# The beginning of a fused gated cross-attention and FP4 MLP block, laid out anew

**Profiler page.** How to read it: one execution, slowest core, us unless ns; L and a number is a source line. 1 busy time by engine, 2 the same in 40 slices (tenths; PEclk the granted TensorE clock), 3 DMA queues, 4 the chain that set the end, 5 groups by cost and what they waited for, 6 DMA issues and landing times.

```text
span 1149.7 us, 16714 instructions
## 1 busy us (share of the span) xinstructions
PE 1049.4 (91%) x5533; PEld 492.9 (43%) x5533; DVE 942.9 (82%) x1971; ACT 448.5 (39%) x746; POOL 565.6 (49%) x571
## 2 busy tenths in 40 slices
PE   5465899989999698899999999999999999999997
PEld 3131444434434233444444444444444444444443
DVE  3688888888988756799989989988989989989963
ACT  2333565564665452233333333333333333333331
POOL 4223768678569434345354354354454454444432
PEclk8777999999999898999999999999999999999998
DMA  6663557566677580333333333333342343333241
GB/s 230 221 217 94 119 168 180 139 177 153 173 193 163 149 229 8 101 88 87 89 82 75 89 87 70 89 91 71 84 96 71 80 96 75 82 90 81 69 88 44
DMA packets 227787, 131.91 MB, mean 115 GB/s; under 512 B 178840, under 2 KB 193952, under 8 KB 227488
## 3 DMA queue, kind: packets, MB, share of 16 engines
q1 hardware_dynamic: 226880, 130.33, 44.2%
q10 hardware_dynamic: 864, 1.05, 0.3%
HBM read 57.68 MB, written 19.66 MB: 67 GB/s over the span
## 4 chain that ended last, share of the span: by engine, by line
PE 70%; DVE 11%; DMA 5%; POOL 5%; issue 4%; ACT 3%; SPq 2%; ACTq 0%; DVEq 0%; POOLq 0%
PE bank L1470 39%; PE bank L1487 19%; PE bank L578 4%; PE bank L656 2%; DVE nm L932 2%; DVE w_maxima L998 2%; PE bank L642 2%; PE bank L630 1%; PE bank L595 1%; DMA x_after_attention<-xr 1%; POOL ohl L425 1%; DMA xr<-in_x_dram 1%; DVE xc L919 1%; POOL ql L421 1%; SPq L253 1%
## 5 line engine op out<-in xcount | busy, mean ns | idle before, releaser
L1470 PE MATMUL bank<-gate_up,qf 128*128 128x512 f16 (+1 forms) x2304 | 466.1, 364 | 8.1 <-DMA qf<-xhl 4.1
L1470 PEld LDWEIGHTS bank<-gate_up,qf 128*128 128x128 f16 x2304 | 226.4, 98 | 246.3 <-issue 10.2
L1487 PE MATMUL bank<-down_w,h_across 128*128 128x512 f16 x1056 | 235.9, 382 | 4.8 <-DMA h_across<-h_parts 4.8
L1420 POOL TENSOR_TENSOR h<-h,hsn 128x512 f32<-128x512 f32 (+1 forms) x96 | 93.2, 985 | 153.7 <-DVE hsn L1617 153.7
L1487 PEld LDWEIGHTS bank<-down_w,h_across 128*128 128x128 f16 x1056 | 104.0, 99 | 128.4 <-issue 9.0
L1535 ACT ACTIVATE bank<-h 128x512 f32<-128x512 f32 (+1 forms) x96 | 54.3, 566 | 236.5 <-DVE h L1591 236.5
L1428 POOL TENSOR_TENSOR h_parts<-h,h_parts 128x512 f16<-128x512 f32 (+1 forms) x96 | 101.9, 1075 | 0.0
L1572 DVE TENSOR_TENSOR h<-sg,bank 128x512 f32<-128x512 f32 (+1 forms) x96 | 61.0, 636 | 43.3 <-ACT sg L1518 43.3
L1526 ACT CAST h_parts<-h 128x512 f16<-128x512 f32 (+1 forms) x96 | 56.0, 583 | 102.5 <-POOL h L1420 102.5
L1262 POOL TENSOR_TENSOR xc<-xc,xs 128x512 f32<-128x512 f32 x32 | 33.9, 1058 | 114.5 <-DVE xc L1257 114.5
L630 PE MATMUL bank<-woh,ohl 128*128 128x512 f16 x256 | 82.0, 383 | 3.7 <-POOL ohl L425 3.4
(11 more groups left out here) (170 smaller groups left out, 1600.0 us busy)
## 6 DMA issues: line engine op xcount, KB each, us to landing
xc<-in_x_dram SPq DMA_DIRECT2D x8, 1024.0 KB, 5.2
qs<-qh SPq DMA_DIRECT2D x64, 128.0 KB
xr<-in_x_dram SPq DMA_DIRECT2D x8, 1024.0 KB, 5.3
x_after_attention<-xr SPq DMA_DIRECT2D x32, 256.0 KB, 3.1
xc<-x_after_attention SPq DMA_DIRECT2D x32, 256.0 KB, 2.9
yr<-x_after_attention SPq DMA_DIRECT2D x32, 256.0 KB, 2.9
out_dram<-yr SPq DMA_DIRECT2D x32, 256.0 KB, 2.0
qs<-ql SPq DMA_DIRECT2D x32, 128.0 KB
```

What stands on the lines that cost most here:

```text
L1420: g.tensor_tensor(blocks(hb[p][:, a:b]), blocks(hb[p][:, a:b]), per_block(hsn[:, a // BLK:b // BLK], WIDE[c] // BLK), ALU.mult).then_inc(s ...
L1470: m = mm(bank[GU_BANKS[c][half]][:, 0:WIDE[c]], xt[:, a, :], w[:, kt, col:col + WIDE[c]], start=n == 0, stop=n == 3 * KT - 1)
L1487: m = mm(bank[7][:], across(ft, h), w[:, ft, :], start=ft == 0 and n == 0, stop=ft == FT - 1 and n == 2)
```

**Old kernel.**

- time, median of 3 (range): 1154.78 us (1153.94 to 1154.97)
- the profiled execution: time, span: 1151.5 us, 1149.7 us
- busy: PE, DVE, ACT, POOL: 91%, 82%, 39%, 49%
- mean granted TensorE clock over the span: 0.96 of full speed
- granted clock, 15 to 110 us: 0.68 to 0.77 of full speed
- PE busy, 15 to 110 us: 52.0 of 95 us
- last operand of `partition_all_reduce` ready, result used (first call): 21.6 us, 31.9 us
- start on the chain of the three block maxima: 67.1, 75.4 and 92.6 us, each 5.9 us
- ScalarE waits in chunk 0 for the block maxima before its first exp: 6.7 us
- the page's forty slices: PE in the first four: 5, 4, 6, 5 tenths

**Task.**

```python
def reference(x, ctx, g_xattn, g_ffn, Wq, bq, Wk, bk, Wv, bv, Wo, bo, w_gate, w_up, w_down):
    def attention(q, kv):
        qh, kh, vh = heads(q @ Wq + bq), heads(kv @ Wk + bk), heads(kv @ Wv + bv)
        attn = softmax(einsum('bhqd,bhkd->bhqk', qh, kh) / sqrt(32))
        return concat(einsum('bhqk,bhkd->bhqd', attn, vh)) @ Wo + bo
    def fp4(x):                          # along the last dim, blocks of 16
        scale = maximum(max(abs(block)) / 6, 1e-12)
        return GRID[searchsorted(MID, abs(x / scale))] * sign(x) * scale
    def ffn(x):
        h = silu(fp4(x) @ fp4(w_gate).T) * (fp4(x) @ fp4(w_up).T)
        return fp4(h) @ fp4(w_down).T
    x = x + tanh(g_xattn) * attention(layernorm(x), ctx)
    return x + tanh(g_ffn) * ffn(layernorm(x))
```

**Patch.** Maxima over partitions: each engine step with `partition_all_reduce` becomes a TensorE transpose of the maxima, a VectorE maximum and diagonal, and a TensorE product with ones. K is scaled by a bound (256 times the largest of the context times the largest of Wk, plus the largest of bk) in ScalarE's read of its product, and V by the like. The splits of Wq, Wo and K read their factor in the split itself, so the passes that scaled them go; the low parts of K and Wo are made by GpSimd. Wq is loaded before the first tokens, w_gate and w_up from ScalarE's queue as soon as the tokens are there, w_down into the place of w_gate's raw copy. The block maxima are cut in five pieces at other places. No unit is quantised in chunk 0, and six in each of chunks 1 to 4.

```diff
-    UNITS_OF = (4, 5, 5, 5, 5, 5, 5, 0)
+    UNITS_OF = (0, 6, 6, 6, 6, 5, 5, 0)
...
+                sp.dma_start(wq_raw, wq.rearrange("(t p) n -> p t n", p=P)).then_inc(s["ld_wq"], 16)
                 sp.dma_start(xc[:], xchunk(x_rows, 0)).then_inc(x_in, 16)
-                sp.dma_start(wq_raw, wq.rearrange("(t p) n -> p t n", p=P)).then_inc(s["ld_wq"], 16)
...
@@ gpsimd @@
-                pool.wait_ge(s["mx_ok"], 1)
-                g.partition_all_reduce(mxa[:, 0:3], mx[:, 0:3], P, ABSMAX).then_inc(s["mxa_ok"], 1)
-                pool.wait_ge(s["mx_ok"], 2)
-                pool.wait_ge(s["mxa_ok"], 1)
-                g.partition_all_reduce(mxa[:, 4:6], mx[:, 4:6], P, ABSMAX).then_inc(s["mxa_ok"], 1)
+                pool.wait_ge(s["k_h"], 1)
+                g.tensor_tensor(kl, kf, kh, ALU.subtract).then_inc(s["k_l"], 1)
...
                     if i == 0:
-                        pool.wait_ge(s["wmx_ok"], 1)
-                        g.partition_all_reduce(w_all, w_max, P, ABSMAX).then_inc(s["wall_ok"], 1)
+                        pool.wait_ge(s["wsplit_h"], 4)
+                        g.tensor_tensor(wol[:], wo_raw, woh[:], ALU.subtract).then_inc(s["wsplit_l"], 1)
+                        pool.wait_ge(s["wsplit_l"], 3)
+                        g.memset(qs[1][3 * DK:P, :, :].bitcast(f32), 0.0).then_inc(s["qs_clear"], 1)
...
@@ tensor @@
+                def maxima_across(n, where, maxima):
+                    pe.wait_ge(s["mx_ok"], n)
+                    w = maxima.shape[1]
+                    nc.tensor.transpose(where[0:w, 0:P], maxima, ident[:]).then_inc(s["mx_t"], 1)
+
+                def maxima_everywhere(n, where, w):
+                    pe.wait_ge(s["md_ok"], n)
+                    mm(where[:, 256:256 + w], ones[0:w, :], mdiag[0:w, 0:w], start=True, stop=True
+                       ).then_inc(s["mx_b"], 1)
...
-                pe.wait_ge(s["ks_dma"], 16 * 3 * G)
-                pe.wait_ge(s["vs_ok"], 2)
-                pe.wait_ge(s["wsplit_l"], 3)
                 for i in range(NCH):
                     body(i)
...
@@ scalar @@
+                act.wait_ge(x_in, 16)
+                act.dma_start(gu_raw[:, 0, :, :], w_gate.rearrange("(t p) n -> p t n", p=P)).then_inc(ld_raw[0], 16)
+                act.dma_start(gu_raw[:, 1, :, :], w_up.rearrange("(t p) n -> p t n", p=P)).then_inc(ld_raw[1], 16)
...
-                normalise(0)
...
+                act.wait_ge(s["fac_ok"], 1)
+                for c in wq_halves:
+                    a.activation(wqh[:, :, c], wq_raw[:, :, c], ACT.Copy, scale=cwq).then_inc(s["wsplit_h"], 1)
                 x_high(0)
...
+                            if i == 0 and mt == 1:
+                                act.wait_ge(s["fac_ok"], 3)
+                                for b in range(B):
+                                    a.activation(v[b][:], bank[6 + b][:], ACT.Copy, scale=cv).then_inc(s["vs_ok"], 1)
+                                a.activation(woh[:], wo_raw, ACT.Copy, scale=cwo).then_inc(s["wsplit_h"], 1)
+                                act.wait_ge(s["wsplit_h"], 3)
+                                a.activation(wo_raw, wo_raw, ACT.Copy, scale=cwo).then_inc(s["wsplit_h"], 1)
...
-                    else:
-                        act.wait_ge(s["wred"], 3)
                     for n in range(H):
...
-                        if i == 0 and n == 7:
-                            for w in here:
-                                unit_magnitude(i, w)
...
@@ vector @@
                     if i == 0:
-                        block_maxima(2)
+                        up_maxima(5, FT)
+                        down_maxima()
+                    if i == 1:
                         weight_powers()
                         unit_scales(i)
...
-                moments(0)
-                stats(0)
-                dve.wait_ge(s["ld_wq"], 16)
...
+                d.tensor_reduce(mx[:, 0:1], wq_raw, AX.XY, ALU.max, apply_absolute_value=True).then_inc(s["mx_ok"], 1)
+                maxima_diagonal(1, bank[0], 5)
+                moments(0)
+                stats(0)
+                maxima_read(1, bank[0], mxa[:, 0:5])
...
+                normalise(0)
+                wq_low(1, wq_halves[0])
                 x_low(0)
+                wq_low(2, wq_halves[1])
...
+                moments(1)
+                stats(1)
+                gate_maxima(0, 5)
+                x_low(1)
+                maxima_diagonal(2, bank[5], 3)
+                gate_maxima(5, FT)
...
+                up_maxima(0, 5)
                 for i in range(NCH):
                     body(i)
```

More of the change, by code:

```diff
@@ L93, in gated_block @@
         ql = sb("ql", [P, KT, CH], f16, ph)
-        raw = [sb(f"w_unit{n}", [P, 512], f32, ph) for n in range(5)]
+        raw = [sb(f"w_unit{n}", [P, 512], f32, ph) for n in range(6)]
         parts2 = sb("w_parts2", [P, 1024], f16, ph)
         am = sb("w_maxima", [P, 2 * FT * XB + KT * FB], f32, ph)
-        wr = sb("w_recip", [P, 5 * XB], f32, ph)
-        wn = sb("w_negscale", [P, 5 * XB], f32, ph)
-        ws = sb("w_scale", [P, 5 * XB], f32, ph)
+        wr = sb("w_recip", [P, 6 * XB], f32, ph)
+        wn = sb("w_negscale", [P, 6 * XB], f32, ph)
         am_gu = am[:, 0:2 * FT * XB].rearrange("p (t w b) -> p t w b", w=2, b=XB)
@@ L106, in gated_block @@
         parts = [bv_b[:].bitcast(f16), tiles.xhl[:].rearrange("p a d -> p (a d)"), parts2[:]]
[L107 to L117, removed]
+        small = sb("small", [P, 72], f32, ph)
+        bcol = small[:, 0:3 * KT]
+        bq_c, bk_c, bv_c = bcol[:, 0:KT], bcol[:, KT:2 * KT], bcol[:, 2 * KT:3 * KT]
+        gates, tg = wsc[:, 13:15], wsc[:, 15:16]
+        mx, mxa, pw, ipw, fac = (small[:, n:n + 8] for n in range(16, 56, 8))
+        aux = sb("aux", [P, CH // 2], f32, ph)
+        zero = aux[64:66, :].bitcast(f16)
+        ones, mdiag, mcol = aux[0:8, 0:P], aux[0:8, P:P + 8], aux[0:8, P + 8:P + 9]
         woh = sb("woh", [P, KT, D], f16, ph)
@@ L125, in gated_block @@
         lt = sb("lt", [P, TC, 2], f32, ph)
[L126 to L129, removed]
+        negmean = small[:, 56:60]
+        ve = small[:, 60:64]
+        rstd = small[:, 64:68]
+        shift = small[:, 68:72]
         nm = sb("nm", [P, TC, H], f32, ph)
@@ L178, in gated_block @@
         qs_dma = [sem(f"qs_dma{p}") for p in range(2)]
-        w_in = [sem(f"w_in{n}") for n in range(5)]
+        w_in = [sem(f"w_in{n}") for n in range(6)]
         w_tr = [sem(f"w_tr{n}") for n in range(3)]
-        w_st = [sem(f"w_st{n}") for n in range(5)]
+        w_st = [sem(f"w_st{n}") for n in range(6)]
         last = NCH - 1
@@ L528, in _ @@
                 pe.wait_ge(s["ident_ok"], 2)
-                pe.wait_ge(s["ld_b"], 32)
-                nc.tensor.transpose(bank[4][:, 0:2 * KT], brow[:], ident[0:2 * KT, 0:2 * KT]).then_inc(s["bcol_ok"], 1)
+                pe.wait_ge(s["ld_b"], 48)
+                nc.tensor.transpose(bank[4][:, 0:3 * KT], brow, ident[0:3 * KT, 0:3 * KT]).then_inc(s["bcol_ok"], 1)
                 pe.wait_ge(s["ld_k"], 32)
@@ L538, in _ @@
                 for mt in range(KT):
-                    o = bank[mt // 2][:, (mt % 2) * B * LKV:(mt % 2 + 1) * B * LKV]
+                    o = bank[6 + mt // 2][:, (mt % 2) * B * LKV:(mt % 2 + 1) * B * LKV]
                     for c in range(CT):
@@ L542, in _ @@
                 m.then_inc(s["k_ps"], 1)
+                def maxima_across(n, where, maxima):
[3 more added lines that the diff above has]
+                def maxima_everywhere(n, where, w):
+                    if n == 1:
+                        pe.wait_ge(s["const_step"], 2)
+                    pe.wait_ge(s["md_ok"], n)
+                    mm(where[:, 256:256 + w], ones[0:w, :], mdiag[0:w, 0:w], start=True, stop=True
+                       ).then_inc(s["mx_b"], 1)
+                maxima_across(1, bank[0], mx[:, 0:5])
+                maxima_everywhere(1, bank[0], 5)
                 def transposes(i):
@@ L586, in max_scores @@
                     t, hg = divmod(n, HG)
+                    if i == 0 and n == 3:
+                        pe.wait_ge(s["mx_rd"], 2)
                     if n >= 4:
@@ L624, in out_product @@
                             pe.wait_ge(s["x1_ok"], TC * i)
+                        if i == 0 and t == 0 and kt0 == 0:
+                            pe.wait_ge(s["wsplit_l"], 3)
                         n = 3 * kt0
@@ L666, in body @@
                         transposes(i + 1)
-                        q_product(i + 1, 0, 16)
+                        if i == 1:
+                            pe.wait_ge(s["of_ok"], HG)
+                            maxima_across(3, bank[6], w_max)
+                        q_product(i + 1, 0, 12)
+                        if i == 0:
+                            maxima_across(2, bank[5], mx[:, 5:8])
+                        q_product(i + 1, 12, 16)
+                        if i == 0:
+                            maxima_everywhere(2, bank[5], 3)
+                            pe.wait_ge(s["ks_dma"], 16 * 3 * G)
```

(129 more changed lines are left out.)

171 lines of the change are left out of this document (77 added, 94 removed).

**Estimate beforehand.** The prediction took a chain of waits, with no engine full, to bound the first 125.5 us. Gross 28 us won, less 6 and 2 us given back, made 20 us net: 1135 us, range 1124 to 1146.

**Outcome.** Slower: a run takes 0.6% more time than it did.

The changed kernel takes 1159.65 us (median of 5, 1157.99 to 1163.51) against 1153.94 us (median of 5, 1149.91 to 1154.97): 1.006 times as long, 95% interval 1.0033 to 1.0087. It is slower by 0.6%. The profiled execution took 1163.51 us, the longest of the five, with a span of 1161.7 us; the one before had 1149.7 us. So the two profiles differ by 12.0 us where the medians differ by 5.7 us; part of that lies in the start, where the profiled execution reached chunk 1 3.8 to 4.8 us later than four other kernels with the same start.

A forecast was written before the change was run, and what follows sets the result against it.

The forecast's parts named there:

- the start: First 125.5 us, up to chunk 1's first work: no engine full, a chain of waits holds it; 28 us gross to win.
- GpSimd's reduction over partitions: Before the first Q product and at Q's low part: waits of 11.03 and 6.04 us; 8 and 5 us net won.
- Wo's split: Before chunk 1's transposes: TensorE waits 4.33 us for it; GpSimd now does it beside them, 4 us won.
- w_down's maxima: In the start, on VectorE: the exps no longer wait for them; part of the 7 us counted for block maxima.
- The new form of the reduction: In the start: two tiny TensorE steps and two VectorE steps replace GpSimd's reduction, an estimated 2 us.
- the four units that left it: End of chunk 0: units no longer quantised there free about 4 us, as VectorE rounded 1.4 us a unit.
- the block maxima: In the start, 6.0 us each on VectorE: work remains, but first pieces fall where VectorE waited; 7 us won.
- given back: Chunks 1 to 4: one more unit each, up to 1.5 us a chunk, 6 us; weights' powers in chunk 1, 2 us.
- the weights' powers: Chunk 1: powers and scales now stand behind its row maxima, 2 us more.
- rival: Chunks 1 to 4: six units hold the attention's bank 6 us each, early loads delay first Q; 1160 us, chance 0.04.

**Why the prediction was wrong.**

The prediction was 1135 us, range 1124 to 1146, with 93% on faster. The kernel takes 1159.65 us and is slower by 0.6%.

Two marks of time are used here. The start is what lies ahead of chunk 1's first work, VectorE's low part of the next chunk's tokens; a chunk lasts from there to the next chunk's like work. Inside it stands the low part of the row maxima, after which the scores can start.

The start was right in kind and sized too small. It was to reach chunk 1's first work 28 us earlier. It did so 34.1 us earlier in the profiled run (91.27 against 125.40 us), and 38 to 39 us earlier in four other kernels with the same start (86.5 to 87.5 us). Each named part is seen: GpSimd's reduction over partitions no longer holds the first product (11.03 us of waiting) nor Q's low part (6.04 us), Wo's split no longer holds the second chunk's transposes, and the exps do not wait for w_down's maxima. The new form of the reduction was put at 2 us; the product with ones ended 1.4 us after VectorE had the maxima (14.0 to 15.4 us). The first Q product starts at 26.35 us where it started at 36.71, 10.4 us earlier for 8 forecast, and the last read of the first chunk's Q ends at 38.9 us for 54.9, 16.0 us for 13. Behind it the second chunk's tokens are now the limit (their load is 10.4 us of the chain). The end of chunk 0, from its row maxima's low part to chunk 1's first work, fell from 33.5 to 19.1 us; that is 14.4 us, where the forecast had 4 us for the four units that left it and a share of 7 us for the block maxima.

The step that failed is "given back". It was summed to 8 us: 6 us for the sixth unit in four chunks (VectorE's two roundings and the later release of a bank) and 2 us for the weights' powers. It measured 47.7 us over chunks 1 to 5. The main cause of the measured outcome, worth more than the whole loss, is a term that the prediction put at nothing: where the sixth unit's last pieces stand in two engines' streams. ScalarE makes a unit's high part one per Q quarter, so a sixth one falls behind the last Q quarter; GpSimd has the low part ahead of the attention output's low parts. So GpSimd stood 5.0 us for ScalarE, TensorE stood 5.4 us for GpSimd in front of the output product, and the row maxima, which come behind it, were late: the stretch up to them took 107.1 us in chunks 2 to 5 against 79.4 before. With only ScalarE's copy of the sixth high part moved one step earlier, all work kept, the stretch took 82.9 us and the kernel 1137.5 us, 0.986 times the kernel before. That move alone is worth 22.1 us, where the change had lost 5.7 us.

The prediction looked at how busy the engines were in a middle chunk (VectorE 42.27, TensorE 46.47 of 50 us) and priced the added work. The line that counts, `before[2 + mt:3 + mt]` in ScalarE's part with mt up to 3, is the same in both kernels, so the diff does not show it: with five units its last slot was empty, and with six it is filled behind everything else.

The order of the streams is not all of the 47.7 us. Moving the copy took 19.3 us out of chunks 1 to 5; leaving the sixth units out as well took another 14.0 us; and 14.4 us stayed with five units in each chunk. So the sixth unit's work was mis-sized too. With the copy moved, chunks 1 to 4 took 204.4 us, and with five units 187.2 us: 17.2 us, where the prediction had 6. The whole kernel gained only 8.2 us by it (1129.3 us), as that kernel, which stores four other units twice in place of those it leaves out, was 9.0 us longer from chunk 5 on. With the copy moved the time came within 3 us of the forecast, but partly by luck: the start had won 38.8 us for 28 and chunks 1 to 5 gave back 28.4 us for 8.

Part of the sixth unit's price shows in the traces. Each one puts the first exp of its chunk off by 2.0 us. VectorE's normalising of the next tokens, four instructions, took 1.91 us in each of chunks 1 to 4 before, 2.9 to 5.0 us in the changed kernel and 5.6 to 5.7 us with the copy moved. In the longer cases GpSimd's add of the output bias ran beside it for a part or all of the time: in chunk 1 that add ran from 135.2 to 140.8 us in the changed kernel, beside the normalising, and before it came 2 us after it. TensorE's transposes of these tokens wait for it. No run isolated this. In chunk 1 there are the weights' powers and scales besides, put at 2 us: with five units, as before, the chunk still took 47.9 us against 41.6. Moving these 3.4 us ahead of the row maxima brought nothing in the time (1160.9 us). The rest of the 14.4 us is open.

TensorE's clock goes with it. After the gap in front of the output product the granted clock was 0.73 of full speed for 9 us, while it stayed at 1.00 in the like stretch with the copy moved. But the gap is the smaller part of it. Over chunks 2 to 5 TensorE's matmuls were 179.1 us busy in the changed kernel and 174.8 us with the copy moved, against 164.3 us before. In chunk 2 they were 45.0 us busy at a clock of 0.91, 44.4 us at 0.94 with the copy moved, and 41.0 us at 1.00 with five units, so there the slowness came mostly with the sixth unit. In the changed kernel the clock also falls to 0.50 in the last 3 us of the chunk, behind the slow normalising. By the Trainium skill (Trainium Architecture — The Big Picture, "What this means for kernel authors") TensorE runs at 1.2 or 2.4 GHz depending on recent activity; the trace agrees, with an output matmul of 0.63 us behind the gap and 0.38 us elsewhere.

The prediction named a rival, six units that hold the attention's bank by 6 us in each of four chunks, with a time of 1160 us. It had the right time by the wrong way. In the changed kernel the larger part of the loss in chunks 2 to 5 lies ahead of the row maxima, 27.6 of 37.0 us, and the early loads did not delay the first Q. Behind the row maxima chunks 1 to 4 did lose about what the rival said, 19.6 us, and 23.5 us with the copy moved; but the bank is a small part of it, as in chunk 2 the first exp came 9.3 us after the row maxima's low part before, 10.2 us in the changed kernel and 11.5 us with the copy moved. Six units with the copy moved give 1137.5 us. The rival was given a chance of 0.04, too small for a change that adds items to streams whose order is fixed.

**What to carry to other kernels.**

Where streams are in a fixed order, price an added item by its position as well as by its length: ask which engine has it ahead of work that is ready, and what the piece it needs stands behind. A loop that hands out items by slices has a last slot that nobody looked at; check where it falls when the count rises. Price the length, too, by what runs beside it: here a unit that was put at 1.5 us a chunk cost 4.3 us a chunk even in its better place. A stall that starts two engines away (here ScalarE, GpSimd, TensorE) is found by following one chunk's timelines, not from busy shares, which were lower after the change (TensorE 45.0 of 54.4 us in chunk 2, 40.8 of 44.8 us before) while the time was longer.

**What the runs showed of the hardware.**

GpSimd's `partition_all_reduce` runs in 0.4 us, but the traces show large gaps around it. GpSimd's timeline of the kernel before:

```profile
31.52 0.39 POOL L414 PARTITION_ALL_REDUCE mxa<-mx  x1 [9.32 <-issue]
43.87 0.38 POOL L417 PARTITION_ALL_REDUCE mxa<-mx  x1 [11.96 <-DVE mx L1108]
50.94 1.14 POOL L421 TENSOR_TENSOR ql<-qf,qh 128x512 f16<-128x512 f32 x1 [6.69 <-issue]
```

The first call stood 9.32 us with its inputs ready (the last at 21.6 us), the second followed its input at once, and the ordinary subtraction behind it stood 6.69 us. A third call, at 100.0 us, also followed its input at once, and the ordinary multiplication behind it stood 6.9 us. The Trainium skill (GPSIMD Engine Reference, "2.1 Instruction dispatch") puts the first call of a freshly loaded kernel at about 6 us more for the load of its code, with no instruction in the profile; here the trace agrees in kind, with 9.32 us. The trace shows a gap of like size, 6.69 and 6.9 us, also on the way back to an ordinary instruction.

VectorE's tensor_scalar on float32 took about three times as long beside GpSimd's float32 adds. VectorE's timeline in chunk 2, of the kernel before, and then of the changed kernel with ScalarE's copy for the sixth unit moved earlier:

```profile
205.92 1.91 DVE L919 TENSOR_SCALAR xc<-xc,rstd,shift 128x512 f32<-128x512 f32 x4
```

```profile
181.04 5.74 DVE L945 TENSOR_SCALAR xc<-xc,small 128x512 f32<-128x512 f32 x4
```

In the same two timelines GpSimd's four adds stand as follows.

```profile
208.01 5.02 POOL L434 TENSOR_TENSOR xr<-xr,bo_b 128x512 f32<-128x512 f32 x4 [2.75 <-DMA xr<-in_x_dram]
```

```profile
180.99 5.50 POOL L424 TENSOR_TENSOR xr<-xr,bo_b 128x512 f32<-128x512 f32 x4 [0.60 <-DMA xr<-in_x_dram]
```

Before, they start 0.2 us after VectorE's four are done. In the other kernel both start within 0.1 us of each other, and VectorE's take 5.74 us for 1.91 us, GpSimd's 5.50 for 5.02 us. The Trainium skill (GPSIMD Engine Reference, "1. Specifications") says that GpSimd's way to SBUF is shared with VectorE and contended by VectorE instructions in a two-port mode or with two SBUF inputs; the trace agrees that the two slow each other, and does not show VectorE's mode.
